# Transposing attention probabilities with a diagonal of reciprocal row sums in a decoder layer

**Trace summary.** How to read it: one execution, slowest core, us unless ns; L and a number is a source line. 1 busy time by engine, 2 the same in 40 slices (tenths; PEclk the granted TensorE clock), 3 DMA queues, 4 the chain that set the end, 5 groups by cost and what they waited for, 6 DMA issues and landing times. The chain is left out here.

```text
span 3819.7 us, 63379 instructions
## 1 busy us (share of the span) xinstructions
PE 3460.9 (91%) x19798; PEld 2047.0 (54%) x19798; DVE 2218.9 (58%) x3884; ACT 1746.1 (46%) x4467; POOL 1726.2 (45%) x3100
## 2 busy tenths in 40 slices
PE   5899999999999999999999999999999994477776
PEld 4455555555555555555555555555555562233333
DVE  3555555555555555555555555555555554588887
ACT  2444444444444444444444444444444442355554
POOL 0455455545554555454555444555555540133332
PEclk9999999999999999999999999999999996588888
DMA  3111111111111111111111111111111104100000
GB/s 137 59 45 46 45 46 45 46 56 68 45 46 45 46 45 46 56 68 45 46 45 46 45 46 56 68 45 46 45 46 45 45 12 151 36 6 8 8 8 14
DMA packets 62311, 181.66 MB, mean 48 GB/s; under 512 B 7952, under 2 KB 8080, under 8 KB 51216
## 3 DMA queue, kind: packets, MB, share of 16 engines
q1 hardware_dynamic: 61968, 177.39, 12.6%
HBM read 164.79 MB, written 12.58 MB: 46 GB/s over the span
## 5 line engine op out<-in xcount | busy, mean ns | idle before, releaser
L468 PE MATMUL A<-xt,wqkv_sb 128*128 128x512 f32 x2048 | 985.1, 624 | 12.7 <-DMA cw<-in_convw 8.9
L961 DVE SCALAR_TENSOR_TENSOR cv<-A,cw,cv 128x511 f32<-128x511 f32 (+2 forms) x768 | 573.9, 747 | 468.0 <-ACT cv L745 449.8
L468 PEld LDWEIGHTS A<-xt,wqkv_sb 128*128 128x128 f32 x2048 | 400.9, 201 | 440.6 <-issue 433.3
L1174 POOL TENSOR_TENSOR gle<-con,cur 128x512 f32<-128x512 f32 x128 | 136.2, 1085 | 1046.1 <-PE A L479 1046.1
L533 PE MATMUL A<-wout_sb,yT 128*128 128x512 f32 x1024 | 477.3, 610 | 25.1 <-ACT yT L813 25.1
L509 PE MATMUL A<-wz_sb,xt 128*128 128x512 f32 x1024 | 458.0, 595 | 12.7 <-DVE cv L961 7.8
L1201 POOL TENSOR_TENSOR Xs<-Xs,Xd 128x126 f32<-128x126 f32 (+22 forms) x992 | 381.5, 385 | 77.7
L1198 POOL TENSOR_TENSOR Xd<-As,Xs 128x126 f32<-128x126 f32 (+22 forms) x992 | 369.3, 372 | 79.1 <-DVE As L995 8.4
L759 ACT ACTIVATE th<-cv 128x512 f32<-128x512 f32 x256 | 161.3, 630 | 439.2 <-DVE cv L961 439.2
L745 ACT ACTIVATE cv<-A,cw 128x512 f32<-128x512 f32 x256 | 175.4, 685 | 355.7 <-PE A L468 341.1
L509 PEld LDWEIGHTS A<-wz_sb,xt 128*128 128x128 f32 x1024 | 191.5, 191 | 248.0 <-issue 248.0
(11 more groups left out here) (190 smaller groups left out, 6390.6 us busy)
## 6 DMA issues: line engine op xcount, KB each, us to landing
wqkv_sb<-in_wqkv SPq DMA_DIRECT2D x64, 1024.0 KB, 6.4
wz_sb<-in_wz SPq DMA_DIRECT2D x32, 1024.0 KB, 7.2
wout_sb<-in_wout SPq DMA_DIRECT2D x32, 1024.0 KB, 5.8
wn<-in_w SPq DMA_DIRECT2D x8, 1024.0 KB, 5.2
a_x<-in_x SPq DMA_DIRECT2D x4, 1024.0 KB, 5.2
xT_scratch<-xts SPq DMA_DIRECT2D x4, 1024.0 KB, 3.9
xt<-xT_scratch SPq DMA_DIRECT2D x4, 1024.0 KB, 4.8
b_xacc<-in_x SPq DMA_DIRECT2D x4, 1024.0 KB, 5.6
```

The costliest lines, as they stand in the source:

```text
L468: last = pe.matmul(slot(kind, m)[:, :], wqkv_sb[:, k, n * P:(n + 1) * P], xt[:, k, :], start=(k == 0), stop=(k == HC - 1))
L961: ins = dve.scalar_tensor_tensor(o, slot(kind, m)[:, 0:T - j], cw[:, par, n, TAPS - 1 - j:TAPS - j], o, ALU.mult, ALU.add)
L1174: pool.tensor_tensor(gle[:, c % 2, :, :], le, per_head(cur[:, par, GLOG, c, :]), ALU.mult)\
```

**Starting point.**

| What | Value |
| --- | --- |
| Median time (3 runs) | 3822.82 us (3817.57 to 3829.63) |
| Profiled execution: its time, its span | 3821.51 us, 3819.7 us |
| TensorE, VectorE busy | 3460.9 us (91%), 2218.9 us (58%) |
| ScalarE, GpSimd busy | 1746.1 us (46%), 1726.2 us (45%) |
| One period of the tile pipeline (3584.16 to 3614.88 us) | 30.72 us, 16 of them |
| GpSimd scaling, 128x512, line 1708 | 128 instructions, 1041 ns each |
| TensorE transposes of 128x128, line 1517 | 512 instructions, 87.4 us idle ahead of them, 61.6 us of it ended by the scaling |
| GpSimd product of 128x126, line 1201 (another part of the kernel) | 992 instructions, 385 ns each |

**Task.**

```python
def _L0_xattn_ref(q, k, v):
    b, d, m = q.shape
    c = v.shape[1]
    h = 8
    qh = q.reshape(b * h, d // h, m)
    kh = k.reshape(b * h, d // h, -1)
    vh = v.reshape(b * h, c // h, -1)
    scale = 1.0 / jnp.sqrt(jnp.asarray(d // h, dtype=q.dtype))
    qk = jnp.einsum('bdm,bdn->bmn', qh, kh) * scale
    sm = jax.nn.softmax(qk, axis=-1)
    ret = jnp.einsum('bmn,bcn->bcm', sm, vh)
    return ret.reshape(b, c, m)
...
x = x + _L0_attn_ref(_layernorm(x), ...)
x = x + _L0_xattn_ref(_layernorm(x), ctx_2048, ctx_2048)
x = x + _L0_ffn_ref(_layernorm(x), L0_ffn_w1, L0_ffn_w2)
```

**Modification.** GpSimd no longer scales the 128x512 probabilities. It multiplies the 128x128 identity by the reciprocal row sums, which gives a diagonal matrix in a new tile, `over`. TensorE's four transposes per unit, which passed the identity over each block of the probabilities, become four float32 matmuls that pass this diagonal matrix over it, so that the block comes out transposed and scaled. Waits and semaphores stay as they are.

```diff
             Pb = tb("Pb", [P, 4, 512])
+            over = tb("over", [P, 4, P])
...
                     for k in range(HC):
-                        last = pe.transpose(pT[:, k * P:(k + 1) * P], Pb[:, u % 4, k * P:(k + 1) * P], ident)
+                        last = pe.matmul(pT[:, k * P:(k + 1) * P], Pb[:, u % 4, k * P:(k + 1) * P], over[:, u % 4, :],
+                                         start=True, stop=True)
                     last.then_inc(sem("T_full"), 1)
...
                     at(pool, "rsum", t, UN, u + 1)
-                    pool.tensor_tensor(Pb[:, u % 4, :], Pb[:, u % 4, :], rsum[:, u:u + 1].to_broadcast([P, 512]),
-                                       ALU.mult).then_inc(sem("Pn"), 1)
+                    pool.tensor_tensor(over[:, u % 4, :], con[:, C_ID * P:(C_ID + 1) * P],
+                                       rsum[:, u:u + 1].to_broadcast([P, P]), ALU.mult).then_inc(sem("Pn"), 1)
```

**Estimate beforehand.** TensorE bounds a period's first half, then VectorE, then GpSimd's scaling of unit 4 and its transposes. 1.8 + 1.4 - 0.65 = 2.55 us a period, 38 us over 16 thinner-ended periods: 3860 us, 3822 to 3878 us for 8 in 10.

**After the run.** Run time went up by 0.82%.

The change made the kernel slower: 3854.86 us median of 8 runs (3839.29 to 3863.95) against 3822.64 us of 8 runs before (3812.1 to 3829.63), a ratio of 1.0082 with a 95% interval of 1.0062 to 1.0101. The medians are 32 us apart. The profiled execution of after took 3846.51 us, and its span of 3844.7 us is 25.0 us above that of before.

What follows compares the result with a forecast made beforehand.

Steps and rivals of the forecast that it cites:

- TensorE's price: Per period, matmuls for transposes: units 6, 7, 0, 1 together 1.8 us, units 4 and 5 1.4 us, units 2 and 3 nothing.
- GpSimd's saving: Ahead of unit 4's transposes, one GpSimd operation per period falls from 1.05 to about 0.39 us, saving 0.65 us.
- The step that failed: Units 4 and 5 stay at granted clock 0.50, costing 1.4 us; only one GpSimd operation per period is saved on the chain.
- the way to a faster kernel: Clock no longer falls to 0.50 behind the slack: some 3.8 us back a period, kernel near 3803 us; faster by over 0.3%: 0.12.

Runs made afterwards that it cites:

- the tile alone: The kernel before with the new tile `over` allocated and not used; 3817.55 us (10 runs) against 3818.6 us, a ratio of 0.9995.

**Why the prediction was right, and which of its steps missed.**

A period is one pass of the tile pipeline of the last part, 30.72 us before the change. A tile has units 0 to 7; a unit is a 128x512 block of probabilities, which GpSimd scales and TensorE turns in four blocks of 128x128. A period opens with ScalarE's copy of the next tile's context and goes through units 6 and 7, 0 to 3, and 4 and 5.

**The main cause.** The kernel is slower because a float32 matmul of 128x128 takes TensorE twice as long as a transpose of the same block: 0.89 us against 0.44 us for the four blocks of a unit, on stretches where TensorE is the chain. With this half of the change alone (matmul against the identity, GpSimd's scaling as before) the kernel took 3860.3 us against 3818.6 us. With additional matmuls in an idle stretch of both kernels, which held TensorE's granted clock at full in the steady periods of the new one and in two of three of the old one, the change cost 25.7 us (3831.3 against 3805.6 us), and 1.53 us per period at full clock (30.80 against 29.27 us). The Trainium skill, "TensorE: Matmul & The Clock Gate", section "Terms", says that the transpose mode is 4 times faster for FP32; the direction agrees, and this case measures a factor of 2.0 (0.89 to 0.44) at full clock.

**TensorE's price was right in its sum, and partly by luck.** Forecast were 0.45 us for each of the four units 6, 7, 0 and 1, 0.7 us for each of units 4 and 5 at half clock, and nothing for units 2 and 3, 3.2 us per period in all. Measured were 0.92 us (units 6 and 7), 0.96 us (units 0 and 1) and 1.40 us (units 4 and 5, mean of three periods), 3.28 us. That units 2 and 3 are free was shown by a kernel with matmuls for them alone, at a ratio of 1.0002. The luck is in units 4 and 5. The forecast set the length of the transposes' record, 1.12 us, against a distance between starts, 1.78 us, for the matmuls. From start to start the transposes take 0.91 and 0.88 us at half clock and the matmuls 1.87 and 1.84 us, so the price is 0.96 us for each unit and not 0.7. The stretch did grow by 1.92 us in the period in which the clock stayed at half for most of it (granted clock 0.59 from unit 4 on), but by only 1.25 and 1.03 us in the other two, where the clock was low for less of it.

**GpSimd's saving was right in size and wrong as a term by itself.** The forecast was 0.65 us per period, for unit 4 alone, as the other scalings were finished before TensorE came to them. The stretch from the reciprocal of unit 4 to its transposes did go from 1.33 to 0.69 us. But with the transposes kept, this half of the change brought nothing (ratio 1.0009, 0.9997 to 1.0021, and the same period of 30.72 us): ScalarE's exponentials held the next step (0.33 us), and the clock came up later relative to the work (0.30 us). And at full clock a second scaling counts. In the kernel before with the clock held, TensorE waits 0.62 us for unit 6's scaling; with the shorter GpSimd operation it doesn't, and that stretch is 0.78 us shorter (4.45 to 3.67 us). Together the saving is 1.42 us per period at full clock. In the time of whole kernels it isn't resolved: TensorE's half alone has a ratio of 1.0109 and the full change 1.0082, and the two intervals overlap.

**The step that failed** is the one that left the clock, and with it the list of what TensorE waits for, where they were. The forecast of 2.55 us per period took units 4 and 5 and the start of the next period at the granted clock of before, and counted one GpSimd operation. Measured were 1.14 us per period. The stretch from the context copy to unit 6's transposes went from 5.17 to 3.67 us: in the steady periods of before it always began at half clock, in those of after always at full clock, and the scores in it take 1.13 us in place of 2.08. By stretches that is 0.92 + 0.96 + 1.40 - 0.64 - 1.50 = 1.14. The clock alone isn't all of the 1.50 us: holding it in the kernel before takes 0.72 us off this stretch, and the other 0.78 us are the shorter GpSimd operation. The kernels with the clock held give the balance by causes. At full clock TensorE costs 2.95 us (forecast 3.2) and GpSimd saves 1.42 us (forecast 0.65). Time below full clock cost 1.45 us per period in before (30.72 less 29.27) and 1.06 us in after (31.86 less 30.80), so that it gives back 0.39 us (forecast nothing): 2.95 - 1.42 - 0.39 = 1.14. The largest of the three misses is GpSimd's term. The prediction had named the clock, as the way to a faster kernel with 3.8 us back per period; that is over twice the 1.45 us that holding the clock gave the kernel before, and in after the clock still fell to half behind unit 4 (a granted clock of 0.59 and 0.72 in two such stretches).

What moved the clock isn't fully isolated. TensorE's idle time ahead of unit 4 went from 4.38 us in before to 3.74 us with matmuls in place of transposes, and to 3.10 us in after. In steady state every period of the first starts at half clock, several of the second do, and none of the third. The idle time isn't all of it: with GpSimd's half alone it is 3.75 us too, and every period starts slowly. Nor is it the idle time together with more work in the slack: with matmuls for units 2 and 3 alone it is 3.74 us, the mean clock went from 0.83 to 0.87, and still every period starts slowly and the mean period is 30.72 us. What is left is the longer work of the other units, perhaps that of units 4 and 5 behind the idle time; no run changes these alone. "TensorE: Matmul & The Clock Gate" of the Trainium skill, section "Part 4: PE-mode transpose", says that transposes don't count as busy for the clock as matmuls do; no run here can separate that from the longer time that the matmuls take.

**The total** of 3860 us came close to the measured 3854.9 us partly by luck. The forecast was 38 us more, from 2.55 us in each of 16 periods, a little less in the thin first and last ones. The two traced executions have only 15 us of their 25 us in and behind the tile periods, which is where the change acts; 10 us lie ahead of them, where eight traces of eight kernels scatter over 12.6 us with no relation to the change. The medians are 32 us apart. The traced execution of after is one of the faster ones (3846.5 us), and several slower ones had a lower mean clock (0.935 to 0.939 against 0.941). Whether their tile periods started at half clock more often, like those with TensorE's half alone, isn't known, as they weren't traced.

**What to carry to other kernels.**

Folding a scale into a float32 transpose isn't free: the product with a diagonal took twice the TensorE time of a transpose, so here it could pay only where TensorE has slack and the scaling engine is what others wait for. Price an operation by the distance to its successor, not by the length of its records, in both kernels that are compared, and take a saving off the sum only after following it past the next engine's list. Where a periodic kernel idles close to where the clock falls, a change can also move the clock, and with it which waits count: hold it in both kernels to see the change's own price, and look whether it was held in each period.

**What the runs showed of the hardware that was not expected.**

Three different kernels (before, the tile alone, and GpSimd's half alone) have the same steady period of 30.72 us, though the last one's GpSimd operation is 0.64 us shorter; with matmuls for units 2 and 3 the periods are 30.63, 30.98 and 30.55 us, again 30.72 us in the mean. In the one with GpSimd's half alone 0.33 us went to ScalarE's list and 0.30 us to a later rise of the clock; why the sum comes out at the same period each time is open. And additional work made the kernel before faster: four unused matmuls of 128x512 per period, in an idle stretch, brought its period from 30.72 to a mean of 29.54 us and the kernel from 3820.2 to 3805.6 us.
